# A triangular solve on VectorE, its sixteen heads in two groups by turns

## The edit

Each product and each sum of a leaf becomes two, for heads 0 to 7 and for heads 8 to 15. The order within a column is product of the first group, product of the second, sum of the first, sum of the second. A sum waits for the product of its own group, and the next column's product for its own group's sum; after the last column there is a wait for both. The count of steps in a chunk rises from 69 to 125.

```diff
-DVE_STEPS = 69
+DVE_STEPS = 125
...
+                halves_of_heads = [slice(0, HH), slice(HH, H)]
+
                 def leaf(i):
 
+                    summed = {}
                     for j in range(LEAF - 1):
                         k, t = LEAF - 1 - j, i * LEAF + j
                         part = tmp[:, 0:H * k].rearrange("p (h d) -> p h d", h=H)
-                        link(mul(part, column(leafm[c], j).rearrange("p (h l) t -> p h l t", h=H)[:, :, i],
-                                 z3[:, :, t:t + 1].broadcast_to([P, H, k])))
-                        link(add(z3[:, :, t + 1:t + 1 + k], z3[:, :, t + 1:t + 1 + k], part))
+                        lm = column(leafm[c], j).rearrange("p (h l) t -> p h l t", h=H)[:, :, i]
+                        made = []
+                        for hs in halves_of_heads:
+                            if j:
+                                need(summed[hs.start])
+                            made.append(mark(mul(part[:, hs], lm[:, hs],
+                                                 z3[:, hs, t:t + 1].broadcast_to([P, HH, k]))))
+                        for hs, made_at in zip(halves_of_heads, made):
+                            need(made_at)
+                            rows = z3[:, hs, t + 1:t + 1 + k]
+                            summed[hs.start] = mark(add(rows, rows, part[:, hs]))
+                    need(marks[0])
```

## The program it belongs to

```python
def step(St, inp):
    kt, qt, vt, at, bt = inp
    Sk = jnp.einsum('bhij,bhj->bhi', St, kt)
    err = Sk - vt
    Sn = at[..., None] * St - (bt[..., None] * err)[..., None] * kt[:, :, None, :]
    ot = jnp.einsum('bhij,bhj->bhi', Sn, qt)
    return (Sn, ot)
...
_, outs = jax.lax.scan(step, S0, (k, q, v, a, beta))
out = outs.transpose(1, 0, 2, 3)
o = (out - mu) * jax.lax.rsqrt(var + 1e-05) * ln_g + ln_b
return (o * g).reshape(Bb, Ss, H * DV) @ Wo.T
```

## Where the time went without the edit

| what | before |
|---|---|
| time, median of 3 runs | 3703.32 us (3703.04 to 3703.55) |
| the profiled execution's own time | 3701.54 us |
| its span in the trace | 3699.7 us |
| TensorE, matmuls | 2856.6 us, 77% |
| VectorE | 2929.4 us, 79% |
| GpSimd | 1911.5 us, 52% |
| ScalarE | 1566.9 us, 42% |
| products into `tmp` from `leafm` (in L1368) | 1792, seven widths |
| sums L1371 `z<-z,tmp` (all nine forms) | 638.2 us, 1984 x 322 ns |

### One profiled run, no edit

One profiled execution on the slowest core, in us unless ns is written; L12 is line 12 of the kernel. 1 busy time (PEld: TensorE's weight loads), 2 busy tenths in 40 slices (PEclk: granted clock), 3 DMA queues, 4 the chain that ended last, 5 costly groups with the idle time before them and its releaser, 6 DMA issues. The chain is left out here.

```text
span 3699.7 us, 65513 instructions
## 1 busy us (share of the span) xinstructions
PE 2856.6 (77%) x17728; PEld 2240.3 (61%) x17728; DVE 2929.4 (79%) x7421; ACT 1566.9 (42%) x3670; POOL 1911.5 (52%) x2792
## 2 busy tenths in 40 slices
PE   6999997466677777777777777777777777777799
PEld 4888886344455655565556566556555665556466
DVE  3888886788888878887888888888878887888455
ACT  3666665233333333333333333333333333333465
POOL 1555554577755554555555545555545555654222
PEclk7999999677788888888888888888888888988899
DMA  8454354443455544554444554454445544545654
GB/s 320 146 170 152 131 170 155 139 126 111 138 177 155 145 141 140 176 161 141 146 153 141 154 158 151 142 158 143 140 141 177 160 140 145 155 144 154 228 189 138
DMA packets 545239, 578.28 MB, mean 156 GB/s; under 512 B 253440, under 2 KB 461568, under 8 KB 524288
## 3 DMA queue, kind: packets, MB, share of 16 engines
q1 hardware_dynamic: 472944, 307.07, 28.0%
q0 software_dynamic: 18528, 140.79, 11.4%
q10 hardware_dynamic: 53424, 126.51, 10.7%
HBM read 421.63 MB, written 156.84 MB: 156 GB/s over the span
## 5 line engine op out<-in xcount | busy, mean ns | idle before, releaser
L1371 DVE TENSOR_TENSOR z<-z,tmp 128x112 f32<-128x112 f32 (+8 forms) x1984 | 638.2, 322 | 69.9 <-DVE tmp L1368 1.7
L1368 DVE TENSOR_TENSOR tmp<-leafm,z 128x112 f32<-128x112 f32 (+6 forms) x1792 | 575.9, 321 | 64.3 <-DVE z L1371 3.1
L414 DVE SCALAR_TENSOR_TENSOR st<-bank,cw,st 128x256 f32<-128x256 f32 x1152 | 463.0, 475 | 94.7 <-ACT st L380 94.7
L1060 PE MATMUL bank<-kn,utc 128*128 128x512 f32 x512 | 353.4, 829 | 184.8 <-DVE z L1492 184.4
L907 POOL TENSOR_TENSOR us<-z,suf 128x256 f32<-128x256 f32 x64 | 47.4, 741 | 718.2 <-DVE uc L1368 718.2
L345 PE MATMUL bank<-xn,w 128*128 x1536 | 358.3, 382 | 18.3 <-DVEq L400 18.3
L820 POOL TENSOR_TENSOR decay<-decay,inb 128x64 f32<-128x64 f32 (+5 forms) x390 | 295.8, 758 | 139.5 <-DVE leafm L1368 114.1
L970 PEld LDWEIGHTS bank<-xn,wblk 128*112 128x112 f32 x2688 | 349.8, 196 | 22.7 <-issue 20.9
L970 PE MATMUL bank<-xn,wblk 128*112 128x128 f32 x2688 | 361.9, 293 | 0.0
L435 POOL TENSOR_TENSOR st<-st,sg 128x768 f32<-128x768 f32 x129 | 233.5, 1810 | 239.5 <-ACT sg L369 230.4
L1219 ACT ACTIVATE xn<-bank 112x256 f32<-112x256 f32 x168 | 64.5, 384 | 663.4 <-PE bank L970 662.7
(11 more groups left out here) (175 smaller groups left out, 6029.3 us busy)
## 6 DMA issues: line engine op xcount, KB each, us to landing
spill<-st SPq DMA_DIRECT2D x136, 640.0 KB, 7.1
inb<-spill ACTq DMA_DIRECT2D x66, 1024.0 KB, 5.0
leafm<-leaf_dram SPq DMA_DIRECT2D x65, 896.0 KB
gram<-g_dram SPq DMA_DIRECT2D x130, 256.0 KB, 6.4
grams<-gq_dram SPq DMA_DIRECT2D x65, 384.0 KB
nb<-betas ACTq DMA_DIRECT2D x66, 256.0 KB, 5.5
ospill<-ob ACTq DMA_DIRECT2D x66, 256.0 KB, 2.4
kqd<-kqd_dram SPq DMA_DIRECT2D x65, 256.0 KB
```

The source lines that it names most:

```text
L414: ins = dve.scalar_tensor_tensor(out=acc, in0=taps_ps[h % 2][i][:, tap:tap + BLK].rearrange("p (c t) -> p c t", c=CPP), scalar=cw[:, w0:w0 ...
L1060: pe.matmul(bank_z[g % 2][:], utc[:, g * P:(g + 1) * P], kn[:, g * 512:(g + 1) * 512], start=True, stop=True).then_inc(s_mm.sem, 1)
L1368: return dve.tensor_tensor(o, x, y, ALU.mult)
L1371: return dve.tensor_tensor(o, x, y, ALU.add)
```

## On the chip

Slower: a run takes 0.58% more time than it did.

The changed kernel takes 3727.36 us, the median of 15 runs (3707.94 to 3752.16), against 3703.55 us before (3701.38 to 3710.44): 1.0058 times as long, 95% interval 1.0042 to 1.0074. It is slower by 24 us, and its runs spread over 44 us where those of before spread over 9. The profiled execution took 3714.29 us, so it is one of the quicker ones and shows about half of the loss.

The account below looks back on a forecast made before the run. VectorE was taken to set the pace through each leaf's fourteen dependent operations. 64 x 0.22 + 32 x 0.22 + 128 x 0.11 = 35 us, about half lost to TensorE waits, left 18: 3685 us, range 3640 to 3745.

Parts of the forecast that it names:

- quiet leaf: VectorE leaf with GpSimd quiet: the second group runs under the first's latency; 0.22 us saved a leaf.
- half the gain: First two leaves of a chunk, beside GpSimd: halving still saves, counted as 0.11 us in each of 128 leaves.
- strongest way to slower: Each GpSimd operation passes one VectorE instruction, now half the work: 0.13 us five times in 128 leaves, 3737 us; slower 0.37.
- the wide columns: Within a leaf on VectorE: wide columns give back about 0.09 us of the gain lost to limited overlap.
- the sum had 0.56: Four halves of 56 elements on VectorE need 4 x 0.14 = 0.56 us where two links ask for 0.50.
- Waits that do not move: Waits on TensorE that stay put: about half of the 35 us gain lost to them, leaving 18 us.

## Review

### Why the prediction was wrong

**What it said.** 3685 us, 0.5% faster: a quiet leaf 0.22 us shorter, the first two leaves of a chunk half of that, part of it swallowed by waits. (A leaf is the chain of seven products and seven sums that the change splits; a chunk has four leaves.) The kernel became 0.58% slower, 3727.36 us. The range, 3640 to 3745 us, held the time; the direction was wrong.

**The main cause: the first leaf of a chunk runs beside GpSimd, where halved instructions lose.** It went from 6.60 to 7.60 us, 64 us in 64 chunks, which ate the 60 us that the other three leaves won: all 256 leaves took 1262.8 us before and 1266.7 after. With the first leaf put back to whole instructions and the other three halved, the kernel took 3686.65 us, 0.55% faster than before; with the first leaf alone halved it took 3772.06 us, 1.84% slower. With GpSimd's decays replaced by memsets, which read nothing, the first leaf took 3.64 us whole and 3.46 halved: without GpSimd's reads halving does not lose.

The step that failed is the one that gave these leaves "half the gain", 0.11 us, with no row behind it. The row that the prediction itself quoted, a sum of 16 elements held for 1.16 us until GpSimd's operation of 1.26 us ended, shows the smallest instruction held as long as GpSimd's operation lasts. The traces bear it out: of the first leaf's widest instructions, those that took over 0.2 us more than the shortest of their width took 0.55 us more on average whole (112 elements) and 0.54 halved (56), and such instructions of all widths rose from 5.8 to 10.4 a leaf. The prediction had this as its strongest way to slower, at 3737 us, and took it for the less likely case. Its size for that case, five holds of 0.13 us or 0.65 us a leaf before the gain, was too small for the first leaf, which lost 1.00 us net, so about 1.25 before a gain like that of the third and fourth leaf. That 3737 lies near the measured time is luck: by its sum the path would have grown by 34 us through the leaves, and all leaves together grew by 4.

The page "SBUF — State Buffer" of the Trainium skill, section "Who interferes with whom", says that a VectorE instruction with two inputs in SBUF contends with a GpSimd instruction that reads SBUF, not with one that only writes it. The trace agrees: a pair of halves took 0.81 us beside two copies and 0.32 us beside two memsets.

**The second leaf** looks like a gain, 5.54 to 5.09 us, but that goes with GpSimd being further on: where the first leaf stayed whole, the halved second one took 6.00 us.

**The quiet leaf** was right in mechanism and nearly in size: the third and fourth leaves won 0.23 and 0.26 us on average, where 0.22 was counted, and the single one at 2055.88 us after, against the one at 2039.24 before, 0.35 (3.64 to 3.29). In that one the 0.09 us that the wide columns were to give back did not show: a column of 56 elements a group takes 0.52 us from one column's first product to the next (2055.88 to 2056.40), where the sum had 0.56.

**The step that was missing: TensorE's clock.** The leaves' sum is nearly unchanged, so it does not explain 24 us, and the prediction has no term for the clock. What moved is how long TensorE's clock stood at 1.2 GHz: 932 us before and 965 after in the profiled executions (the share 2 x (1 - mean granted clock) of the span, at 0.874 and 0.870). Four products into the state (L1060), behind the errors of a chunk, took 1.98 us at a granted clock of 1.0 and 3.78 at 0.5. TensorE's timeline of the kernel before, behind the errors of a chunk and then behind its first leaf:

```profile
2019.76 1.98 PE L1060 MATMUL bank<-kn,utc 128*128 128x512 f32 x4 [1.95 <-DVE z L1492]
...
2026.92 0.33 PE L1013 MATMUL bank<-cst,uc 128*128 128x128 f32 x1 [3.43 <-DVE uc L1368]
2027.79 0.69 PE L1025 MATMUL bank<-gram,uts 128*128 128x256 f32 x2 [0.54 <-ACT uts L1189]
2028.32 3.50 PE L1060 MATMUL bank<-kn,utc 128*128 128x512 f32 x4
```

The same two places after the change:

```profile
2035.47 3.47 PE L1060 MATMUL bank<-kn,utc 128*128 128x512 f32 x4 [2.36 <-DVE z L1504]
...
2043.74 0.33 PE L1013 MATMUL bank<-cst,uc 128*128 128x128 f32 x1 [3.04 <-DVE uc L1368]
2044.61 0.69 PE L1025 MATMUL bank<-gram,uts 128*128 128x256 f32 x2 [0.54 <-ACT uts L1189]
2045.14 3.42 PE L1060 MATMUL bank<-kn,utc 128*128 128x512 f32 x4
```

The three slow groups follow waits of TensorE for VectorE of 3.43, 2.36 and 3.04 us, the quick one a wait of 1.95. One chunk does not tell the two kernels apart, though, since a slow group stands in both. Over all 64 chunks the group behind the errors took over 2.7 us 43 times before and 47 times after; the group behind the first leaf 22 times before and 43 times after. The second count goes with the first leaf: 17 with the first leaf put back to whole instructions, 43 with the first leaf alone halved, and 5 and 4 (whole and halved) with GpSimd's decays replaced by memsets, where the first leaf is short.

Among the 15 runs after, time and clock go together: 3752.16 us at 0.860 and 3707.94 to 3715.04 at 0.871. At 0.871 the runs of the kernel before took 3704.13 to 3712.82 us, nearly the same; most of its runs stand at 0.872 to 0.874. As an estimate from the 1.98 and 3.78 us above, about half of the time at 1.2 GHz is lost. Taken off each run, that half leaves on average 3235 us before, 3228 after, 3238 with the first leaf put back and 3230 with the first leaf alone halved, though the medians lie between 3687 and 3772.

That the clock is cause and not only company has the support of one more pair: spare transposes in TensorE's waits raised the clock to 0.896 in both profiled executions, and then the kernel with whole leaves took 3695.27 us and the one with halves 3674.55, with every added instruction still there. Part of that is a higher clock of the runs with halves; at equal clocks (0.890, 0.896 and 0.900) the halves were 4, 11 and 0 us slower. So most of the 24 us goes with the clock, and up to 11 may not.

**Waits that do not move** were counted as half of the gain, by guess. With GpSimd's decays replaced by memsets nothing of it was left: with halves the leaves were 80 us shorter, and the kernels took 3506.79 us whole and 3506.43 halved. The clock was lower there too (92 us longer at 1.2 GHz), so how much of it is waits and how much the clock is not separated.

**What stays open.** Why the clock stands lower for longer after the change. Over the 64 chunks TensorE's waits of over 0.8 us add up to about the same (548 us before, 540 after); those for the end of a second leaf fell from 135 to 72 us and those for a first rose from 100 to 160. The lower level moved with them: from the start of a first leaf to the end of the second it stood 318 us before and 406 after, from there to the next chunk's first leaf 488 and 430. That this shift does it is argued, not shown. And the 13 us by which the profiled execution is longer do not stand where the clock is lower: VectorE's time between a third and a fourth leaf rose from 317 to 328 us, with 44 and 47 us at the lower level. That TensorE comes late there because of slow work earlier is not shown.

### What to carry to other kernels

Splitting a chain of VectorE instructions into two interleaved groups hides the latency between them (0.35 of 3.64 us in one quiet leaf, 0.26 on average in the fourth), but only where GpSimd does not read SBUF at the same time: here a hold was paid per instruction (0.55 us on the widest ones whole, 0.54 halved), so fewer and larger ones won. Ask it leaf by leaf: the same edit was worth -16 us with the first leaf left out and +69 us on the first leaf alone. And before counting a saving on VectorE, look at what TensorE will do while it waits: 80 us of shorter leaves bought nothing where its clock stood at the lower level 92 us longer.

### What the runs showed of the hardware

- Two half instructions on independent data overlap: a pair of 56 elements each takes 0.34 us, where one of 112 takes 0.28, and a pair can be followed by its dependent pair at 0.26 us. A rule on the page "VectorE: DVE Perf Modes" of the Trainium skill, section "Rules for kernel authors", is to lower the number of chained operations rather than the semaphores; in the quiet leaf 28 instructions took 3.29 us and 14 took 3.64, so there the measurement goes the other way, and beside GpSimd it goes the page's way.
- The longer code has more holes. Inside the leaves of the profiled executions stand gaps of 0.19 to 0.29 us that come at the same place once per turn of the loop (about 345 us): 21 of them, 4.8 us, before, and 56, 14.1 us, after, while the instruction queue's packets rose from 208 to 254. That these are waits for code is read from the two counts, not tested. It is 9 us on VectorE, and not the main cause: the kernel with the first leaf whole and the others halved has 56 such gaps too (14.2 us) and is faster than before.
- The same kernel's executions differ by 44 us after the change and by 9 before it (15 runs each; 17 more of the kernel before differ by 16), along with the granted clock: after the change, from 0.871 to 0.860 the time rises by 44 us.
